# An attention and gated-FFN layer on one core: the output bias written into PSUM by ScalarE instead of added by TensorE, with new orders on all engines

**Profiler page.** The page is one execution under the profiler, slowest core; times in us unless marked ns, Lnnn a source line. Parts: engine busy times, 40 slices in busy tenths (PEclk is TensorE's granted clock), DMA queues, the critical chain, the costliest instruction groups (busy, mean ns, idle before and its releaser), DMA issues.

```text
span 244.1 us, 6242 instructions
## 1 busy us (share of the span) xinstructions
PE 217.1 (89%) x2057; PEld 185.1 (76%) x2057; DVE 203.8 (83%) x1059; ACT 159.7 (65%) x421; POOL 193.3 (79%) x226
## 2 busy tenths in 40 slices
PE   0599739989799989998999999999999998999991
PEld 0454426655587948998899989989999988899990
DVE  4689999999999989998999899889999955446451
ACT  2248873686677868987587765768648627654541
POOL 6766929478999899799989999989898895275441
PEclk9999977999799999999999999999999999999997
DMA  6985563413000000000100010010001001001011
GB/s 153 228 222 133 105 164 101 87 24 68 0 4 0 3 0 5 0 0 4 43 3 0 3 46 1 4 43 3 1 3 43 1 4 43 3 0 43 3 43 43
DMA packets 8099, 10.23 MB, mean 42 GB/s; under 512 B 1282, under 2 KB 7044, under 8 KB 8068
## 3 DMA queue, kind: packets, MB, share of 16 engines
q1 hardware_dynamic: 7540, 8.73, 12.9%
q0 software_dynamic: 528, 1.11, 3.3%
HBM read 5.52 MB, written 2.10 MB: 31 GB/s over the span
## 4 chain that ended last, share of the span: by engine, by line
PE 48%; POOL 22%; DVE 13%; ACT 8%; issue 4%; DMA 2%; SPq 1%; POOLq 0%; DVEq 0%; ACTq 0%
PE GU L319 6%; PE GU L321 5%; PE GU L320 5%; POOL rn L1678 5%; POOL pr L1718 5%; POOL pr L1713 4%; DVE hot L1257 3%; DVE m L1204 3%; PE LP L376 3%; PE GU L462 3%; PE X L396 3%; PE LP L367 3%; PE Y L462 2%; DMA pT<-lb_in 2%; PE X L319 2%
## 5 line engine op out<-in xcount | busy, mean ns | idle before, releaser
L319 PE MATMUL GU<-rThi,fhi 128*128 128x256 f32 x176 | 52.0, 295 | 2.0 <-DVE rTlo L1137 1.1
L321 PE MATMUL GU<-rThi,flo 128*128 128x256 f32 x176 | 50.0, 284 | 0.0
L320 PE MATMUL GU<-rTlo,fhi 128*128 128x256 f32 x176 | 49.9, 284 | 0.0
L1725 POOL TENSOR_TENSOR hlo<-gates,hhi 128x256 fp32r<-128x256 f32 (+1 forms) x48 | 35.1, 736 | 11.7 <-ACT hhi L704 11.5
L1204 DVE MAX8 m<-lg 128x8 f32<-128x68 f32 x256 | 37.3, 214 | 0.5 <-ACT lg L739 0.5
L319 PEld LDWEIGHTS GU<-rThi,fhi 128*128 128x128 f32 x176 | 33.5, 191 | 4.8 <-DVE gates L1247 1.9
L1718 POOL TENSOR_TENSOR pr<-pr,r 128x1024 f32<-128x1024 f32 x16 | 31.2, 1948 | 3.5 <-DVE r L1227 3.4
L321 PEld LDWEIGHTS GU<-rThi,flo 128*128 128x128 f32 x176 | 33.6, 191 | 0.0
L320 PEld LDWEIGHTS GU<-rTlo,fhi 128*128 128x128 f32 x176 | 33.6, 191 | 0.0
L1257 DVE TENSOR_SCALAR hot<-rep,sought 128x2048 bf16<-128x2048 bf16 (+1 forms) x36 | 28.8, 831 | 1.4 <-DMA rep<-rep 1.4
L810 ACT ACTIVATE gates<-GU 128x256 f32<-128x256 f32 (+1 forms) x48 | 18.0, 378 | 17.0 <-PE GU L321 16.9
(11 more groups left out here) (144 smaller groups left out, 675.6 us busy)
## 6 DMA issues: line engine op xcount, KB each, us to landing
rep<-rep SPq DMA_DIRECT2D x24, 128.0 KB, 2.5
out<-rep SPq DMA_DIRECT2D x8, 256.0 KB, 2.1
rep<-idx_in POOLq DMA_DIRECT2D x8, 128.0 KB, 3.8
x<-x_in SPq DMA_DIRECT2D x1, 1024.0 KB, 8.0
x<-x_in SPq DMA_DIRECT2D x2, 256.0 KB, 3.8
x<-x_in SPq DMA_DIRECT2D x1, 512.0 KB, 4.8
pT<-wq_in SPq DMA_DIRECT2D x1, 256.0 KB, 3.9
pT<-lb_in SPq DMA_DIRECT2D x1, 256.0 KB, 5.6
```

Source lines behind the costliest of these rows:

```text
L319: pe.matmul(out, lh, rh, start=first, stop=False, skip_group_check=True)
L320: pe.matmul(out, lh, rl, start=False, stop=False, skip_group_check=True)
L321: return pe.matmul(out, ll, rh, start=False, stop=last, skip_group_check=True)
L1725: pool.tensor_tensor(hlo[0:rows, f, :], h32[0:rows, f % 2, :], hhi[0:rows, f, :].bitcast(F32), ALU.subtract).then_inc(s_hlo, 1)
```

**Timings so far.**

| | us |
|---|---|
| time, median of 3 (lowest, highest) | 246.93 (245.06, 248.80) |
| the profiled execution's own time | 245.92 |
| its span in the profile | 244.1 |
| busy: PE / DVE / Pool / ACT | 217.1 / 203.8 / 193.3 / 159.7 |
| mean granted TensorE clock | 0.973 of full |

**Computes.**

```python
# x: 2048 x 256, 16 heads of 16, 64 latents
xn = layernorm(x)
Q = xn @ Wq.T + bq;  V = xn @ Wv.T + bv
logits = einsum(Q, latent) / sqrt(16)              # t x 64 for each head
w, idx = top_k(logits, 4);  w = softmax(w)
attn = (sum_k w * latent[idx] + V) @ Wo.T + bo     # bo is the bias of this case
x = x + layernorm(attn)
gate, up = layernorm(x) @ lut[gate_idx].T, layernorm(x) @ lut[up_idx].T   # 688 wide
x = x + layernorm((silu(gate) * up) @ lut[down_idx].T)
```

**Change tried.** The sixteen matmuls with ones and the tiles for them go. The bias is loaded broadcast to all 128 partitions. ACT finds its mean once, and for each group writes bias minus mean over both PSUM tiles of the output product, once the low part of the attention has been read from that bank; the output product then accumulates on it. Of the masking multiplications `probs`, Pool did the first tile of each group (8 of 16), and now does that of groups 0 to 3 alone (4 of 16); DVE does the others. A tile that Pool masks has its shifted logits written back into `lg`, one that DVE masks has them in `pr`. The lists of all five engines are given in another order.

```diff
-POOL_PICKS = {(0, 0), (1, 0), (2, 0), (3, 0), (4, 0), (5, 0), (6, 0), (7, 0)}
+POOL_PICKS = {(0, 0), (1, 0), (2, 0), (3, 0)}
...
-        ones = sb("ones", [P, P], F32R)
...
-        bo32 = sb("bo32", [P, D])
-        bohi = sb("bohi", [P, D], F32R)
-        bo2 = sb("bo2", [P, D], F32R)
+        bo = sb("bo", [P, D])
...
-            for r in (0, BO_LO):
-                sp.dma_start(bo32[r:r + 1, :], bo_d.rearrange("(a n) -> a n", a=1)).then_inc(s_wo, 16)
+            sp.dma_start(bo[:, :], bo_d.rearrange("(a n) -> a n", a=1).broadcast_to([P, D])).then_inc(s_wo, 16)
...
             def attn_out(g):
+
                 pe.wait_ge(s_alo, g + 1)
+                pe.wait_ge(s_bo, g + 1)
                 if g == 0:
-                    pe.wait_ge(s_one, 1)
-                    pe.wait_ge(s_wlo["wo"], 2)
+                    pe.wait_ge(s_wlo["wo"], 1)
                 for t in range(NT):
-                    pe.matmul(X[:, t, :], ones[:, :], bo2[:, :], start=t == 0, stop=False, skip_group_check=True)
                     for c in range(KC):
...
+            def bias_out(g):
+
+                if g == 0:
+                    act.wait_ge(s_ceno, KC + 1)
+                act.wait_ge(s_alo, g + 1)
+                act.activation(X[:, :, :], bo[:, :].rearrange("p (a n) -> p a n", a=1).broadcast_to([P, NT, D]),
+                               ACT.Identity, bias=nm_o[:, KC:KC + 1]).then_inc(s_bo, 1)
```

The orders, on TensorE around the first groups and the lookups (the other lists change in the same manner):

```diff
             look_up(0, 3)
+            look_up(1, 0)
             logits(0, 0)
+            look_up(1, 1)
+            look_up(1, 2)
             logits(0, 1)
-            look_up(1, 0)
-            look_up(1, 1)
+            weights_rest(0)
+            look_up(1, 3)
             turn_x(1)
-            weights_rest(0)
...
```

More of the change, by code:

```diff
@@ L212, in build @@
         s_alo = sem("attn_lo")
+        s_bo = sem("bias_in_psum")
         s_o = sem("attn_out_in_psum")
@@ L491, in _ @@
             look_up(2, 2)
+            look_up(2, 3)
             weights_rest(1)
-            look_up(2, 3)
             q(1)
+            logits(1, 0)
+            turn_probs(0, 0)
             look_up(3, 0)
+            logits(1, 1)
+            v(0)
+            weights_rest(2)
             look_up(3, 1)
-            weights_rest(2)
-            logits(1, 0)
+            turn_probs(0, 1)
             look_up(3, 2)
-            v(0)
-            logits(1, 1)
+            weigh(0)
+            turn_x(2)
@@ L502, in _ @@
             look_up(3, 3)
             look_up(4, 0)
+            q(2)
+            weights_rest(3)
+            attn_out(0)
             look_up(4, 1)
-            weights_rest(3)
+            logits(2, 0)
             look_up(4, 2)
-            turn_probs(0, 0)
             look_up(4, 3)
-            turn_probs(0, 1)
+            logits(2, 1)
+            turn_probs(1, 0)
+            look_up(5, 0)
             weights_rest(4)
-            look_up(5, 0)
+            turn_residual(0)
+            turn_probs(1, 1)
@@ L557, in _ @@
             weigh(2)
+            gate_up(1, 0)
+            look_up(8, 1)
+            gate_up(1, 1)
+            look_up(8, 2)
+            q(4)
+            look_up(8, 3)
+            attn_out(2)
+            logits(4, 0)
             weights_rest(8)
-            gate_up(1, 0)
-            q(4)
+            gate_up(1, 2)
             down(0, 0)
-            gate_up(1, 1)
+            logits(4, 1)
             down(0, 1)
-            attn_out(2)
+            gate_up(1, 3)
+            turn_probs(3, 0)
@@ L591, in _ @@
+            turn_probs(4, 1)
+            down(1, 5)
+            turn_x(6)
+            v(4)
             gate_up(2, 3)
[L592 to L595, removed]
+            weigh(4)
             gate_up(2, 4)
-            turn_residual(3)
-            turn_probs(4, 1)
+            down(2, 0)
+            q(6)
             gate_up(2, 5)
[L600 to L604, removed]
@@ L605, in _ @@
-            q(6)
             down(2, 1)
             attn_out(4)
+            gate_up(3, 0)
+            logits(6, 0)
+            down(2, 2)
             gate_up(3, 1)
-            down(2, 2)
-            logits(6, 0)
             down(2, 3)
+            logits(6, 1)
+            down(2, 4)
+            turn_residual(4)
             gate_up(3, 2)
-            down(2, 4)
+            down(2, 5)
             turn_probs(5, 0)
-            down(2, 5)
-            logits(6, 1)
+            v(5)
+            turn_probs(5, 1)
@@ L617, in _ @@
             gate_up(3, 3)
-            turn_residual(4)
+            turn_x(7)
+            weigh(5)
             gate_up(3, 4)
-            turn_probs(5, 1)
-            v(5)
+            down(3, 0)
             gate_up(3, 5)
-            weigh(5)
-            turn_x(7)
-            down(3, 0)
+            down(3, 1)
+            q(7)
+            attn_out(5)
+            down(3, 2)
             gate_up(4, 0)
-            q(7)
+            down(3, 3)
+            logits(7, 0)
             gate_up(4, 1)
-            attn_out(5)
@@ L870, in wo_hi @@
                 last.then_inc(s_whi, 1)
[L871 to L874, removed]
             first_table()
             wq_hi()
+            xT_hi(0)
             blocks_hi()
-            xT_hi(0)
             mean_x(1)
+            q_hi(0)
@@ L907, in _ @@
+            xT_hi(2)
+            ffn_weights_hi(3)
+            exps(1, 0)
+            bias_out(0)
+            q_hi(2)
+            mean_x(4)
+            squares_attn(0)
+            top_exps(1, 1)
+            squares_x(4)
+            exps(1, 1)
+            logits(2, 0)
+            squares_residual(0)
             ffn_weights_lo(3)
             ffn_weights_hi(4)
-            probs_turned(0, 0)
-            probs_turned(0, 1)
-            mean_x(4)
-            top_exps(1, 0)
-            attn_hi(0)
@@ L933, in _ @@
+            rT_hi(0)
             probs_turned(1, 0)
-            tanh(0, 1)
+            probs_turned(1, 1)
+            ffn_weights_hi(5)
+            ffn_weights_lo(5)
             top_exps(2, 0)
-            probs_turned(1, 1)
-            h_hi(0, 0)
+            attn_hi(1)
+            tanh(0, 0)
+            bias_out(1)
+            top_exps(2, 1)
             xT_hi(3)
             exps(2, 0)
-            attn_hi(1)
-            top_exps(2, 1)
+            squares_x(5)
+            centre_down(6)
@@ L942, in _ @@
+            tanh(0, 1)
+            ffn_weights_hi(6)
+            squares_attn(1)
+            ffn_weights_lo(6)
+            tanh(0, 2)
+            q_hi(3)
+            squares_residual(1)
+            h_hi(0, 0)
+            exps(2, 1)
+            logits(3, 0)
+            h_hi(0, 1)
             centre_down(7)
-            tanh(0, 2)
+            rT_hi(1)
+            tanh(0, 3)
             ffn_weights_hi(7)
-            q_hi(3)
-            ffn_weights_lo(7)
-            exps(2, 1)
-            squares_attn(1)
@@ L961, in _ @@
             tanh(0, 5)
+            top_exps(3, 0)
+            h_hi(0, 4)
+            xT_hi(4)
+            exps(3, 0)
+            tanh(1, 0)
+            attn_hi(2)
+            top_exps(3, 1)
+            h_hi(0, 5)
+            bias_out(2)
+            q_hi(4)
             centre_down(8)
+            tanh(1, 1)
             ffn_weights_hi(8)
-            top_exps(3, 0)
-            xT_hi(4)
+            squares_attn(2)
             ffn_weights_lo(8)
-            h_hi(0, 4)
-            tanh(1, 0)
@@ L988, in _ @@
             tanh(1, 4)
-            h_hi(1, 2)
             rT_hi(2)
+            squares_x(6)
+            top_exps(4, 0)
+            probs_turned(3, 1)
+            xT_hi(5)
+            attn_hi(3)
             squares_down(0)
-            top_exps(4, 0)
             h_hi(1, 3)
+            bias_out(3)
             h_hi(1, 4)
-            probs_turned(3, 1)
             tanh(1, 5)
             tanh(2, 0)
+            exps(4, 0)
+            q_hi(5)
             top_exps(4, 1)
-            attn_hi(3)
@@ L1015, in _ @@
             squares_down(1)
-            logits(5, 1)
-            h_hi(2, 2)
-            rT_hi(3)
-            probs_turned(4, 1)
+            probs_turned(4, 1)
+            top_exps(5, 0)
+            tanh(2, 2)
+            h_hi(2, 0)
+            exps(5, 0)
+            h_hi(2, 1)
+            h_hi(2, 2)
+            xT_hi(6)
+            tanh(2, 3)
+            attn_hi(4)
+            top_exps(5, 1)
+            tanh(2, 4)
+            bias_out(4)
             h_hi(2, 3)
-            tanh(2, 4)
@@ L1052, in _ @@
             xT_hi(7)
+            top_exps(6, 0)
+            h_hi(3, 3)
+            top_exps(6, 1)
+            tanh(3, 4)
             exps(6, 0)
-            top_exps(6, 1)
+            bias_out(5)
+            q_hi(7)
+            tanh(3, 5)
+            h_hi(3, 4)
+            squares_attn(5)
             exps(6, 1)
-            h_hi(3, 4)
+            h_hi(3, 5)
             tanh(4, 0)
-            q_hi(7)
-            h_hi(3, 5)
+            logits(7, 0)
+            h_hi(4, 0)
             tanh(4, 1)
-            squares_attn(5)
@@ L1076, in _ @@
             tanh(4, 5)
```

(323 more changed lines are left out.)

522 lines of the change are left out of this document (216 added, 306 removed).

**Outcome.** Run time went up by 2.1%.

The kernel takes 251.16 us after the change (median of 4 runs, 250.71 to 252.12) against 246.51 us before; the ratio is 1.021, with a 95% interval of 1.015 to 1.028. It is slower; whether by more than 2% the interval leaves open. Each ratio here is taken over executions in the faster of the chip's two states, and so it isn't the quotient of the two medians beside it. The profiled execution took 251.01 us, with a span of 249.2 us against 244.1. The median of the kernel before moves a little from one comparison to the next (246.41 to 246.64 us), as it was run again each time.

The account below looks back on a forecast made before the run. TensorE was taken to set the pace where the change acts, DVE at 25 to 50 us. The sum was 246.9 - 1.8 (products) - 1.0 (Pool relieved) - 0.1 (start) = 244.0 us, range 240.5 to 248.0.

Parts of the forecast that it names:

- gave the start a gain of 0.1 us: At the start, attention is ordered further ahead but as many one-hots precede the first gate; credited with 0.1 us.
- The 1.8 us for sixteen products off the full engine: On TensorE, removing sixteen 128x256 products with ones at 0.11 us each saves 1.8 us, most of it showing at the end.
- the forecast gain of 2.9 us: Whole kernel: 1.8 us from products, 1.0 from relieving Pool of masks and 0.1 at the start, off 246.9 us.
- ACT's write would be hidden: Eight ACT writes of 0.60 us, 4.8 in all, before the output product, expected hidden by other groups' queued matmuls.
- 0.6 us longer chain: Each ACT write between attention's low part and the output product lengthens one group's chain by about 0.6 us.
- The strongest way to the slower side: DVE, nearly full with 4.9 us more, delivers late; TensorE waits some 5 us more than saved; about 252 us.
- the 1.0 us that was forecast: Moving four tiles' masking from Pool to DVE lets TensorE recover about 1 us of idle time over all.

**Why the prediction was wrong.**

The forecast was 244.0 us, a gain of about 3 us, with the range ending at 248.0; measured were 251.16 us, 1.021 times the kernel before (1.015 to 1.028).

**The main cause** is DVE's new order in the first 75 us. It sets DVE steps beside wide Pool passes, where they are stretched: a one-hot took 2.81 us in place of 0.73, the low part of Wo 2.97 us in place of 1.01, two more one-hots 2.42 and 2.89 us. DVE was the engine that limited the stretch from 25 to 50 us (24.94 of 25 us busy before the change), and TensorE waited for it: 8.7 us for the low part of xT in place of 2.0, and 6.6 us more idle time in all before 75 us. With the old products kept and only orders and masks new, the kernel took 252.49 us, as slow as with the write. With five DVE steps of the changed kernel moved a few places, and every other engine's list untouched, it took 246.30 us, level with the kernel before (1.001, 0.996 to 1.005). Exchanging one pair of neighbouring steps, so that the low part of Wo took 0.87 us, gave 249.55 us, its four executions all below those of the changed kernel. That prices one stretched step at some 1.6 us. For the other 3.3 us the stretch is not shown to be the whole cause: the five moves also bring the low part of xT of the second group 2.8 us earlier, by placing it ahead of a one-hot, and stretched one-hots were left in the kernel that ran level (a pair in 3.10 us, one in 2.90 us). How these shares divide was not taken apart.

**The step that failed** is the one that gave the start a gain of 0.1 us, because the same 31 one-hots stand before the first gate in both orders. In its place the runs showed a loss of about 5 us: moving five DVE steps took the kernel from 251.16 to 246.30 us. The step looked only at how many one-hots there are. The time of a one-hot was not a constant: the mean went from 831 to 938 ns over 36 of them, with nothing changed in the operation. The count also said nothing of the order among them; seven of those that had stood before the first group's `attn_lo(0)` now stood behind it, and yet that step came at 53.45 us and not at 51.38.

**The 1.8 us for sixteen products off the full engine** was right as a count, and at most in part a gain at the end: under the new orders the kernel with the products took 252.49 us, with ACT's write 251.16 and with neither 251.52, so they cost 1.0 to 1.3 us there, and that within noise. TensorE's busy time rose from 217.1 to 217.6 us with sixteen matmuls fewer, since more of them ran at the lower clock (0.960 of full on average, against 0.973 before). In the kernel whose five steps were moved it is 213.6 us, 4.0 us less for the same 2041 matmuls, at 0.985 of full. So of the 5.8 us between the spans of these two profiled executions, 249.2 and 243.4, 4.0 are clock and 1.8 idle time (the medians lie 4.9 us apart). The forecast had no term for it.

Nor did the forecast gain of 2.9 us appear once the loss was gone: the kernel with five steps moved is level with the kernel before, not faster. Its TensorE gains 1.1 us between 75 and 225 us, but is still idle 22.3 us in the first 75 us, where the kernel before is idle 18.4. What holds it there, the orders of the other engines or the stretched one-hots that are left, was not tested.

**That ACT's write would be hidden** held under the new orders: without any output bias, write or products, the kernel took 251.52 us, like the changed one. It held only there. Written by ACT under the old orders the kernel took 257.57 us, and 251.63 us when four writes stood later. So the write needs an order made for it, which a "0.6 us longer chain" doesn't show. In the first of these ACT stood still 8.3 us in front of the write and TensorE waited 2.9 us for it, in the second 3.6 and 3.9 us; in the changed kernel ACT stood still 4.2 us and TensorE waited nothing. Moving four writes further on in ACT's list gave back 5.9 of the 10.9 us. What the other 5 us are was not tested; ACT's idle time alone doesn't tell them, as the changed kernel has more of it at no cost.

**The masks, and the fear for DVE.** The strongest way to the slower side was named as DVE too full from 125 to 200 us, with about 252 us. The time came near that figure by accident, not that way: DVE rose to 24.79 of 25 us, TensorE was busy 25.00 there, and from 75 to 225 us it gained 2.0 us, twice the 1.0 us that was forecast. Whether the masks or the later orders gave this was not separated. Moving the masks under the old orders changed the time from 257.57 to 258.11 us, within the intervals of the two.

**What to carry to other kernels.**

When a change comes with new orders, price the stretch where the limiting engine is full, not only the stretch where the changed operation stands, and look in the old trace for steps that take a multiple of their median (here a one-hot of 2.78 us, where the median was 0.75, beside a Pool pass): they mark what should not be put side by side. A step that one engine takes between two steps of another can hold up what stands behind it in its list, so place it where its input is already there and its reader isn't yet waiting. Idle time on TensorE can cost twice, once as waiting and once as the lower clock behind it.

**What the runs showed of the hardware.**

**DVE beside Pool.** DVE steps of two kinds, where they met a wide Pool pass, were held until about the pass's end, not slowed in proportion: 2.81 us ending 0.56 us after a 1.95 us pass, and 2.97 us ending 0.3 us after one of 2.46 (of its two instructions the first took 0.48 us and the second, which started just behind the pass, 2.58). These were one-hots (bf16, one tensor read and one written in SBUF) and the low part of Wo (two tensors read from SBUF). The top-four searches and marks, one SBUF tensor each, took their 0.21 us beside Pool as well. It works the other way too: while DVE ran a mask from 44.73 us on, a Pool pass of usually 1.95 us took 3.45. The Trainium skill, SBUF — State Buffer, section "Who interferes with whom", says that DVE in a two-port mode, or reading two SBUF tensors, shares a port pair with GpSimd and that "Whoever issues first gets the shared pair for the whole instruction; the other **fully blocks**". The traces agree in how long a step is held, and in which ones if the one-hot runs in such a mode, which no run here shows by itself; on who is first they don't always follow the recorded starts, since the one-hot of 2.81 us has a start 0.30 us ahead of the pass that held it. In the kernel before, a one-hot that starts 0.23 us ahead of a Pool pass (35.58 against 35.81 us) takes its 0.66 us, and there the pass takes 2.19 us in place of 1.90.

**The clock.** In the changed kernel TensorE idled 4.38 us until 30.72 us, and from 31.4 us its matmuls started every 0.21 us in place of 0.12, the lower of its two levels, 1.2 and not 2.4 GHz, until the 0.12 us were back at 41.9. The kernel before has such a stretch too, shorter: every 0.21 us from 35.9 to 39.8 us. The Trainium skill, TensorE: Matmul & The Clock Gate, Part 1, says that the throttled state is the default and activity releases it. The trace agrees: the first products of the changed kernel start every 0.21 us too (10.44 to 12.57 us), and later ones, from 18.35 us on, every 0.12. In the kernel with five DVE steps moved, where the longest wait for xT was 1.6 us and the longest of all after the first group's start 3.6, the granted clock between 50 and 75 us was 1.00 and not 0.86.
